# Expert blocks: sorted rows loaded in pairs further ahead, expert numbers fetched a block early, counting in bfloat16

## The edit

- SyncE loads two blocks (256 KB) in one transfer, into a ring of 4 pairs instead of 5 blocks. Groups do not cross the batches, so each batch has 12 groups, the last of one block. The load of group g stands in the queue ahead of the stores of group g-4.
- TensorE reads the expert number of block s+2 right after the multiplies of block s+1, instead of that of block s+1 right before them.
- The triangle, the ones and the marks that are counted are bfloat16 instead of float32; GpSimd makes the copy of the triangle.
- The additions of the first batch within the loop are cut in three: the first row at step s, the second at s+1, the statistics at s+2.

```diff
@@ -1126,7 +1126,8 @@
...
     BPB = CH // NB
-    RX, RE = 5, 4
+    RX, RE = 4, 4
+    GB = -(-XB // 2)
     LAG = 4
@@ -1138,11 +1139,12 @@
...
         sd, rs = sb("sd2", [P, TB]), sb("rs2", [P, TB])
-        ones = sb("ones", [P, P])
+        ones = sb("ones", [P, P], BF16)
+        before_b = sb("before_b", [P, P], BF16)
         xT = sb("xT2", [P, CH, KD, HALF])
...
         hot = [sb(f"hot{b}", [P, 2, BB, E]) for b in range(NB)]
-        both = [sb(f"both{b}", [P, BB + 1, E]) for b in range(NB)]
+        both = [sb(f"both{b}", [P, BB + 1, E], BF16) for b in range(NB)]
         m1, m2, first = (sb(n, [P, BB]) for n in ("m1", "m2", "first"))
@@ -1152,7 +1154,7 @@
...
         act_s, hid = [sb(f"act_s{i}", [P, HALF]) for i in range(2)], [sb(f"hid{i}", [P, 2, HALF]) for i in range(2)]
-        xs, eo = [sb(f"xs{i}", [P, D]) for i in range(RX)], [sb(f"eo{i}", [P, D]) for i in range(RE)]
+        xs, eo = [sb(f"xs{i}", [P, 2, D]) for i in range(RX)], [sb(f"eo{i}", [P, D]) for i in range(RE)]
         xsT = [sb(f"xsT{i}", [P, KD, P]) for i in range(3)]
@@ -1179,28 +1181,39 @@
...
 
+        def group(j):
+
+            return j // XB * GB + j % XB // 2, j % XB % 2
+
+        def blocks_of(g):
+            b, i = divmod(g, GB)
+            return range(b * XB + 2 * i, b * XB + min(2 * i + 2, XB))
+
         def last_turns(b, slot_of, ring):
...
         def _(sp):
-            def load(j):
-                if j % XB == 0:
-                    sp.wait_ge(scattered[j // XB], 16 * 2 * BB)
-                if j >= RX:
-                    sp.wait_ge(xsT_full, j - RX + 1)
-                sp.dma_start(xs[j % RX][:], mem[f"xs_dram{j // XB}"][j % XB * P:(j % XB + 1) * P, :]).then_inc(ld_xs[j % RX], 16)
+            def load(g):
+                b, i = divmod(g, GB)
+                j0, j1 = 2 * i, min(2 * i + 2, XB)
+                if i == 0:
+                    sp.wait_ge(scattered[b], 16 * 2 * BB)
+                if g >= RX:
+                    sp.wait_ge(xsT_full, blocks_of(g - RX)[-1] + 1)
+                sp.dma_start(xs[g % RX][:, 0:j1 - j0, :], mem[f"xs_dram{b}"][j0 * P:j1 * P, :].rearrange("(j p) d -> p j d", p=P)).then_inc(ld_xs[g % RX], 16)
 
...
 
-            for j in range(XJ + LAG):
-                if j < XJ:
-                    load(j)
-                if j >= LAG:
-                    store(j - LAG)
+            for g in range(NB * GB + LAG):
+                if g < NB * GB:
+                    load(g)
+                if g >= LAG:
+                    for j in blocks_of(g - LAG):
+                        store(j)
             done = 0
@@ -1211,6 +1224,7 @@
...
             nc.gpsimd.memset(ones[:], 1.0).then_inc(cleared, 1)
+            nc.gpsimd.tensor_copy(before_b[:], before[:]).then_inc(cleared, 1)
             for b in range(NB):
@@ -1383,6 +1397,10 @@
...
 
+                combine_first(n0, n1)
+                combine_second(n0, n1)
+
+            def combine_first(n0, n1):
                 b = n0 // BB
@@ -1391,6 +1409,9 @@
...
                                                    in1=x[:, n, :] if b else acc[:, n, :], op0=ALU.mult, op1=ALU.add).then_inc(first_in, 1)
+
+            def combine_second(n0, n1):
+                b = n0 // BB
                 for n in range(n0, n1):
@@ -1432,6 +1453,7 @@
...
             COMBINE = {XB + 9 + 3 * i: 2 * i for i in range(BB // 2)}
+            SECOND, MEASURE = ({s + by: n for s, n in COMBINE.items()} for by in (1, 2))
             for s in range(-1, XJ + 1):
@@ -1440,8 +1462,11 @@
...
                 if s in COMBINE:
-                    combine(COMBINE[s], COMBINE[s] + 2)
-                    measure(COMBINE[s], COMBINE[s] + 2)
+                    combine_first(COMBINE[s], COMBINE[s] + 2)
+                if s in SECOND:
+                    combine_second(SECOND[s], SECOND[s] + 2)
+                if s in MEASURE:
+                    measure(MEASURE[s], MEASURE[s] + 2)
             mix(4)
@@ -1487,8 +1512,8 @@
...
                 pe.wait_ge(chosen, b + 1)
-                pe.wait_ge(cleared, 1 + NB)
-                nc.tensor.matmul(pos_ps[b], before[:], both[b][:].rearrange("p n e -> p (n e)"), start=True, stop=False)
+                pe.wait_ge(cleared, 2 + NB)
+                nc.tensor.matmul(pos_ps[b], before_b[:], both[b][:].rearrange("p n e -> p (n e)"), start=True, stop=False)
                 for i in range(BB):
@@ -1525,15 +1550,18 @@
...
             def turn_x(j):
-                pe.wait_ge(ld_xs[j % RX], 16 * (j // RX + 1))
+                g, half = group(j)
+                pe.wait_ge(ld_xs[g % RX], 16 * (g // RX + 1))
                 if j >= 2:
...
                 for k in range(KD):
-                    last = nc.tensor.transpose(xsT_ps[j % 2][:, k * P:(k + 1) * P], xs[j % RX][:, k * P:(k + 1) * P], mem["ident"][:])
+                    last = nc.tensor.transpose(xsT_ps[j % 2][:, k * P:(k + 1) * P], xs[g % RX][:, half, k * P:(k + 1) * P], mem["ident"][:])
                 last.then_inc(xsT_full, 1)
 
+            def load_owner(j):
+                owner_of[j] = pe.value_load(table[j // XB][0:1, j % XB:j % XB + 1], min_val=0, max_val=E - 1)
+
             def up_slot(j):
-                owner_of[j] = pe.value_load(table[j // XB][0:1, j % XB:j % XB + 1], min_val=0, max_val=E - 1)
                 pe.wait_ge(xsT_copied, j + 1)
@@ -1569,11 +1597,14 @@
...
             pe.wait_ge(table_done, NB)
+            load_owner(0)
             for s in range(-2, XJ + 1):
...
                     up_slot(s + 1)
+                if 0 <= s + 2 < XJ and s + 2 > 0:
+                    load_owner(s + 2)
                 if 0 <= s < XJ:
```

## The program it belongs to

```python
logits = xf @ Wr + expert_bias
top_v, top_i = jax.lax.top_k(logits, K)
probs = jax.nn.softmax(top_v, axis=-1)
rw = jnp.zeros_like(logits).at[jnp.arange(T)[:, None], top_i].set(probs)
gate = jnp.einsum('td,edf->tef', xf, Wg)
up = jnp.einsum('td,edf->tef', xf, Wu)
h = jax.nn.silu(gate) * up
eo = jnp.einsum('tef,efd->ted', h, Wd)
out = jnp.einsum('te,ted->td', rw, eo)
out = out + jax.nn.silu(xf @ Sg) * (xf @ Su) @ Sd
...
x = _layernorm(x + out, axis=-1)
```

## Where the time went without the edit

| | us |
|---|---|
| median of 3 executions | 1957.87 (1957.13 to 1967.92) |
| the profiled execution, its own time | 1965.35 |
| its span in the trace | 1963.5 |
| TensorE / VectorE / ScalarE / GpSimd busy in the whole span | 1575.6 / 1588.4 / 1455.2 / 1362.3 |
| granted TensorE clock, mean | 0.952 |

### Its profile

How to read it: one execution, slowest core, us unless ns; L and a number is a source line. 1 busy time by engine, 2 the same in 40 slices (tenths; PEclk the granted TensorE clock), 3 DMA queues, 4 the chain that set the end, 5 groups by cost and what they waited for, 6 DMA issues and landing times. The chain is left out here.

```text
span 1963.5 us, 31556 instructions
## 1 busy us (share of the span) xinstructions
PE 1575.6 (80%) x10518; PEld 1291.3 (66%) x10518; DVE 1588.4 (81%) x1544; ACT 1455.2 (74%) x2642; POOL 1362.3 (69%) x617
## 2 busy tenths in 40 slices
PE   7977777777788888878888777888878999987666
PEld 3434777777677777777777766777767767775443
DVE  6676999999899999999999989999984255542236
ACT  3657999999799999989999989999960233321212
POOL 0054999999699999989999979999980022215023
PEclk9987999999899999989999989999999699979999
DMA  3003323233233323323333323333332350004243
GB/s 118 6 6 121 109 108 108 107 107 130 75 108 112 113 108 108 126 90 108 108 108 113 131 79 107 108 108 111 112 120 87 121 189 0 0 12 131 81 124 115
DMA packets 85170, 192.89 MB, mean 98 GB/s; under 512 B 9443, under 2 KB 46527, under 8 KB 85071
## 3 DMA queue, kind: packets, MB, share of 16 engines
q1 hardware_dynamic: 81999, 183.13, 27.3%
q0 software_dynamic: 3072, 8.39, 1.4%
HBM read 165.90 MB, written 25.59 MB: 98 GB/s over the span
## 5 line engine op out<-in xcount | busy, mean ns | idle before, releaser
L889 POOL TENSOR_TENSOR prod<-x,C_all 128x1024 f32<-128x1024 f32 x512 | 1219.4, 2398 | 77.0 <-DVE x L804 43.2
L804 DVE TENSOR_TENSOR_SCAN x<-decay,inp 128x1024 f32<-128x1024 f32 x512 | 1149.4, 2270 | 14.6 <-ACT decay L692 5.3
L709 PE MATMUL inp<-ident,inT 128*128 128x128 f32 x4096 | 558.3, 280 | 261.3 <-DVE x L804 140.6
L686 ACT ACTIVATE inT<-duT,B_now 128x256 f32<-128x256 f32 x1792 | 741.1, 498 | 18.4 <-PE inp L709 18.3
L709 PEld LDWEIGHTS inp<-ident,inT 128*128 128x128 f32 x4096 | 450.2, 143 | 356.6 <-ACT inT L686 149.9
L692 ACT ACTIVATE decay<-delta,rates_now 128x1024 f32<-128x1024 f32 x512 | 559.2, 1142 | 11.8 <-DVE x L804 11.8
L717 PE MATMUL yT<-ident,prod 128*128 128x128 f32 x4096 | 538.4, 275 | 2.7 <-POOL prod L889 2.7
L717 PEld LDWEIGHTS yT<-ident,prod 128*128 128x128 f32 x4096 | 470.0, 143 | 6.1 <-POOL prod L889 3.8
L1061 POOL TENSOR_TENSOR p<-p,den 128x1232 f32<-128x1232 f32 x16 | 36.0, 2249 | 119.8 <-DVE den L1025 119.8
L797 DVE TENSOR_SCALAR inT<-duT,B_now 128x256 f32<-128x256 f32 x256 | 118.7, 464 | 0.3 <-PE inp L709 0.2
L1228 POOL DMA_INDIRECT got<-eo_dram,slot x32 | 30.7, 960 | 120.8 <-DMA eo_dram<-eo 111.7
(11 more groups left out here) (181 smaller groups left out, 1213.1 us busy)
## 6 DMA issues: line engine op xcount, KB each, us to landing
C_all<-C_dram SPq DMA_DIRECT2D x256, 512.0 KB, 3.7
xs_dram<-zero SPq DMA_DIRECT2D x2, 2944.0 KB, 17.3
xs<-xs_dram SPq DMA_DIRECT2D x46, 128.0 KB, 2.2
eo_dram<-eo SPq DMA_DIRECT2D x46, 128.0 KB, 1.7
sz_dram<-sz SPq DMA_DIRECT2D x8, 512.0 KB, 2.6
sz_q<-sz_dram SPq DMA_DIRECT2D x4, 1024.0 KB, 6.6
vo_dram<-vo SPq DMA_DIRECT2D x2, 1232.0 KB
vo_in<-vo_dram SPq DMA_DIRECT2D x2, 1152.0 KB
```

What stands on the lines that cost most here:

```text
L686: last = nc.scalar.activation(inT[n % N_T][:, c, :], chunks(quarter)[:, c, :], ACT.Identity, scale=B_now[s][:, c, col:col + 1])
L709: last = nc.tensor.transpose(inp[i % N_IN][:, c * P:(c + 1) * P], inT[n % N_T][:, c, k * P:(k + 1) * P], mem["ident"][:])
L804: nc.vector.tensor_tensor_scan(state[i % N_STATE][:], decay[i % N_DECAY][:], inp[i % N_IN][:], 0.0, ALU.mult, ALU.add).then_inc(scan_done, 1)
L889: nc.gpsimd.tensor_tensor(prod[i % N_PROD][:], state[i % N_STATE][:], C_all[n % N_C][:], ALU.mult).then_inc(prod_done, 1)
```

## Measured

New time over old: 0.9677, so faster.

The kernel after takes 1899.49 us (median of 4, 1894.58 to 1904.70) against 1962.89 us (4 executions of before, 1957.13 to 1968.76). The ratio is 0.9677 with a 95% interval of 0.9628 to 0.9726: 3.2% faster, 63.4 us by the medians. The spans of the two profiled executions, 1963.5 and 1894.2 us, differ by 69.3 us. Of these, 4.1 us had arisen before the first counting multiply (1753.13 and 1749.01 us), in code that the change leaves as it was, so that part is spread between executions.

The account below looks back on a forecast made before the run. The prediction saw no engine filling the 142 us block loop, paced by late row loads and the expert number's fetch. 63 us less what it gave back made 54; 1957.9 - 54 - 3 gave about 1901 us, range 1882 to 1926.

Parts of the forecast that it names:

- this wait: Block loop: TensorE stands still before its transposes at every second block or so, as a load needs 2.2 us to land.
- The two waits: Block loop, TensorE's weight loads: 39.1 us waiting for row loads and 23.9 us by "issue"; both should go.
- 39.1 us of waiting for rows: Block loop: TensorE's weight loads waited this long for loads of sorted rows; loads issued earlier should remove it.
- 23.9 us of "issue": Block loop: read as the expert number's fetch right before the multiplies using it; fetching earlier should remove it.
- Their sum, 63 us: Block loop: gain from both waits before anything given back, which would leave 1.7 us a block.
- 4 us for VectorE in the steps with additions: Block loop: given back for twelve steps where VectorE has about 2 us of work each.
- 5 us for clock dips and crowded transfers: Block loop: given back for clock dips after a wait and transfers that come closer together.
- some 88 us for the loop: Block loop of the expert stage: 142 us before, less a forecast gain of 54 us.
- The counting: Ahead of the loop: counting multiplies of 3.52 and 1.90 us in float32; bfloat16 estimated to gain 3 us.
- The tail: After the loop: 36 us that keep their length, since the 16 gathers still follow the last store.
- The way to a slower time: Block loop: crowded queues land stores late, copies out wait for their rings, 0.3 us more a block, 1972 us; slower 0.01.

## Afterwards

### Why the prediction was right in its time and wrong in its terms

The forecast was 1901 us with a range of 1882 to 1926 us, and 1899.49 us were measured. That they lie 1.4 us apart is in part luck. The gain forecast was 57 us and the gain measured 63.4 us; the forecast started from a median of 1957.9 us for the kernel before, and with a fourth execution that median is 1962.89 us, which hides 5 us of the difference. Within the gain, too much taken off in the loop and too much hoped for from the counting cancel in part.

**Main cause: loads issued far enough ahead.** Before, the load of a block stood in SyncE's queue behind a store that waited for a block only five places back. The store issue, the load issue and 2.2 us to land then ended just after TensorE wanted the rows: its weight loads waited for rows 29 times in 46 blocks. The first such place, in the timeline of the kernel before:

```profile
1791.28 0.32 SPq L1197 DMA_DIRECT2D eo_dram<-eo  x1
...
1791.64 0.43 SPq L1193 DMA_DIRECT2D xs<-xs_dram  x1
...
1794.13 0.44 PE L1532 MATMUL ebank<-ident,xs 128*128 128x128 f32 x2 [1.88 <-DMA xs<-xs_dram]
```

With the far loads alone in the kernel before, the loop fell from 144.1 to 83.8 us (1904.85 us in all, ratio 0.9720), which is 60.3 of the 64.7 us that the whole change takes from the loop. It is the distance and not the size of a load: single blocks loaded as far ahead gave 1901.16 us and a loop of 79.8 us, and pairs loaded as near as before 1970.47 us (one execution) and a loop of 141.8 us. The prediction named this wait, and this step was right.

**The two waits are not two terms.** The prediction added 39.1 us of waiting for rows and 23.9 us of "issue" (idle time for which the profile shows no wait) in front of the gate and up multiplies, read as the fetch of the expert number, as if each part of the change earned one. Their sum, 63 us, is close to the 64.7 us measured, but adding them as two prices was wrong. With the expert number fetched late again and all else as in the kernel after, the time was 1897.40 us and the loop 79.7 us against 79.4 us: the early fetch earns nothing once the rows are in time. "Issue" was indeed time of the fetch, since it vanishes in the near loop too when only the loads of before are put back; it was seen because TensorE stood at late rows and could only then go on to the fetch. In that loop it counts: with near loads, the other parts of the change kept 19 us (125.1 against 144.1 us). I read these as mostly the fetch, because about 12 us of it have arisen, by the starts of the transposes, before the first additions come; the early fetch alone in the kernel before was not tried. The Trainium skill, "TensorE: Matmul & The Clock Gate", in its section "Architectural detail: the array is 16× 32×32, not 1× 128×128", gives TensorE a queue of 64 instructions. That the late fetch is hidden behind work already queued would agree with it, but no run here measures the depth. The Trainium skill, "DMA: Bandwidth & Descriptors", section "Latency and other measured facts", gives a `tensor_load` a floor of about 600 ns. The trace has 0.30 us for the TENSOR_LOAD instruction itself, and gaps of 0.61 and 0.64 us around it, so the measurement decides: the gap agrees, the instruction is shorter.

**What I gave back was too much.** I took off 4 us for VectorE in the steps with additions and 5 us for clock dips and crowded transfers, and forecast some 88 us for the loop; it took 79.4 us. VectorE cost nothing: spread over three steps, the additions fit at 9.92 busy of 10 us, with steps still 1.63 us long. Put back into one step each, in the kernel with far loads alone, they cost 6.1 us, more than the 4 us I took off; up to 1.7 us of that are gaps in front of the gate and up multiplies, where the late fetch of that kernel shows again behind TensorE's waits for VectorE. Of the 5 us, only the clock was real, and only at the start: from the first transposes to those of the fifth block it took 7.4 us, and 5.3 us in the kernel with far loads alone, which entered the loop at full clock, so 2.1 us. Behind the start the clock went the other way than I took it. The loop of before fell to the lower level several times (a mean granted clock of 0.76 from 1793 to 1800 us, 0.83 from 1820 to 1830 us), and after the change it was 1.00 from 1790 us on. TensorE's busy time in the loop fell from 98.8 to 76.5 us, for which the forecast had no term; how much of these 22 us is the clock, no run separates. Loads took 3.0 us to land instead of 2.2 us and stores 2.7 us instead of 1.7 us (medians), and the distance covered it.

**The counting: 3 us forecast, 0.6 us found.** The prediction put the counting multiplies on the way to the loop. They did become shorter by 3.1 and 1.6 us. But the first count ran beside VectorE's choice of experts for the second batch, which VectorE had to finish before it could use the count; before, it then waited 0.45 us for the count, and after, not at all. Scatters of sorted rows start from there, 16 at 1.27 us each, and the loop waits for the last of them. Counted from the first counting multiply, TensorE ends its own work some 5 us earlier, stands 5.26 us, and starts at a granted clock of 0.50 to 0.52 until 1786 us, the lower of its two levels (1.2 and 2.4 GHz), and 1.00 from 1788 us on. With float32 counting it stood 0.97 us and had 1.00 throughout, and from the first transposes to those of the fifth block it took 5.3 us against 7.4 us (one trace of each). The late fetch of that kernel is not the reason, since with it and bfloat16 counting the stretch took 7.5 us. So this part of the change gained 0.6 us ahead of the loop and lost about 2 us in it.

**The tail** was forecast unchanged, and it was: 34.4 and 34.5 us. The way to a slower time (stores landing so late that the copy out waits, 1972 us) did not come about, with the transfer engines busy 65% instead of 35% of their time.

### What to carry to other kernels

When loads and stores share one queue, count which finished block a load stands behind, and how many steps that leaves until its use, against the time to land. Bigger transfers without more distance gave nothing here: in one execution they made the near loop 16.7 us longer. Waits of one engine in one chain are not to be priced one by one: remove the one that sets the pace, and see which of the others remain. A shortened operation earns only the time until the next thing that was running beside it.

### What the runs showed of the hardware

- A register fetch that stands right before its use cost nothing where TensorE had work ahead of it (a loop of 79.7 against 79.4 us), and showed as 0.64 us of idle time where TensorE had just stood 1.31 us at a wait for rows.
- After 5.26 us without work, TensorE's gate and up multiplies of a block took 2.07 us, at a granted clock of 0.50 to 0.52; at 1.00, further into the loop, they took 1.03 us. After a stop of 0.97 us the clock was 1.00 and they took 1.13 us.
- A load of 256 KB at the loop's start landed after 2.8 us, one of 128 KB after 2.0 us. With single blocks loaded as far ahead the loop thus starts 0.8 us earlier after the first counting multiply (30.5 against 31.3 us).
